# Softplus as one ScalarE function in a fused Mamba and feed-forward kernel

**Profile.** How to read it: one execution, slowest core, us unless ns; L and a number is a source line. 1 busy time by engine, 2 the same in 40 slices (tenths; PEclk the granted TensorE clock), 3 DMA queues, 4 the chain that set the end, 5 groups by cost and what they waited for, 6 DMA issues and landing times. The chain is left out here.

```text
span 2535.8 us, 34194 instructions
## 1 busy us (share of the span) xinstructions
PE 2013.4 (79%) x11908; PEld 1656.8 (65%) x11908; DVE 2000.3 (79%) x3556; ACT 1716.1 (68%) x3002; POOL 2110.9 (83%) x1509
## 2 busy tenths in 40 slices
PE   3476788888888888888788888878888888888766
PEld 1355576676766767676676767666766767676654
DVE  3377979888797979879797887879788887978850
ACT  3265586867767686776768677776867777686543
POOL 0399989898998989998998989898898988989840
PEclk8687999999999999999999999999999999999888
DMA  2302103030300304030130403022030302103000
GB/s 73 112 23 89 54 14 137 1 134 17 119 33 30 122 1 134 18 132 19 41 110 1 134 17 134 17 71 81 1 134 17 134 17 90 62 2 133 9 17 9
DMA packets 71534, 158.37 MB, mean 62 GB/s; under 512 B 11584, under 2 KB 37696, under 8 KB 71104
## 3 DMA queue, kind: packets, MB, share of 16 engines
q1 hardware_dynamic: 71360, 156.18, 18.0%
HBM read 146.71 MB, written 9.44 MB: 62 GB/s over the span
## 5 line engine op out<-in xcount | busy, mean ns | idle before, releaser
L1376 POOL TENSOR_TENSOR ring<-ws_sb,bcb 128x1024 f32<-128x1024 f32 x448 | 1069.5, 2394 | 10.1 <-DMA bcb<-rows 10.1
L1383 POOL TENSOR_TENSOR ring<-ring,bcb 128x1024 f32<-128x1024 f32 x368 | 868.6, 2362 | 154.6 <-DVE state L1091 154.6
L776 ACT ACTIVATE psum_da<-dt,a_sb 128x512 f32<-128x512 f32 x896 | 596.7, 684 | 242.1 <-DVE ring L1079 206.5
L1079 DVE TENSOR_TENSOR_SCAN ring<-psum_da,state,ring 128x512 f32<-128x512 f32 x532 | 652.0, 1267 | 12.3 <-ACT psum_da L776 10.0
L558 PE MATMUL psum_y<-ident,ring 128*128 128x128 f32 x4096 | 558.1, 286 | 71.4 <-POOL ring L1383 71.1
L558 PEld LDWEIGHTS psum_y<-ident,ring 128*128 128x128 f32 x4096 | 501.5, 149 | 158.6 <-POOL ring L1383 84.6
L1079 DVE TENSOR_TENSOR_SCAN psum_da<-psum_da,state,ring 128x512 f32<-128x512 f32 x252 | 323.2, 1282 | 60.9 <-POOL ring L1376 59.7
L590 PE MATMUL psum_f<-h_t,w_sb 128*128 128x256 f32 x1024 | 266.8, 411 | 44.1 <-DVE dt L1212 22.8
L590 PEld LDWEIGHTS psum_f<-h_t,w_sb 128*128 128x128 f32 x1024 | 204.1, 208 | 79.0 <-DVE dt L1212 26.1
L600 PE MATMUL psum_f<-w_sb,wide 128*128 128x257 f32 x1024 | 242.1, 388 | 16.9 <-ACT wide L922 16.9
L600 PEld LDWEIGHTS psum_f<-w_sb,wide 128*128 128x128 f32 x1024 | 191.2, 193 | 46.6 <-ACT wide L922 21.5
(11 more groups left out here) (197 smaller groups left out, 3261.8 us busy)
## 6 DMA issues: line engine op xcount, KB each, us to landing
bcb<-rows SPq DMA_DIRECT2D x224, 512.0 KB, 5.7
x_in<-x SPq DMA_DIRECT2D x16, 512.0 KB, 5.3
bcb<-rows SPq DMA_DIRECT2D x32, 256.0 KB, 4.3
x<-x SPq DMA_DIRECT2D x16, 512.0 KB, 3.7
out<-x SPq DMA_DIRECT2D x16, 512.0 KB, 2.8
w_sb<-w SPq DMA_DIRECT2D x2, 1024.0 KB, 8.5
w_in_sb<-w_in SPq DMA_DIRECT2D x1, 1024.0 KB, 5.4
rows<-soft SPq DMA_DIRECT2D x16, 64.0 KB, 1.6
```

The lines of the kernel that those rows point to most:

```text
L776: e.activation(dst, dt_of(c, m), ACT.Exp, scale=a_sb[:, m, 2 * i + a:2 * i + a + 1]).then_inc(s_da, 1)
L1079: e.tensor_tensor_scan(dst, in0, in1, 0.0 if first(c) else state[:, m, n:n + 1], ALU.mult, ALU.add).then_inc(s_scan, 1)
L1376: e.tensor_tensor(ring[:, p % RING, :, :], wb, bcb[:, 2 * i:2 * i + 2, 0, :], ALU.mult).then_inc(s_u, 1)
L1383: e.tensor_tensor(ring[:, p % RING, :, :], ring[:, p % RING, :, :], bcb[:, 2 * i:2 * i + 2, 1, :], ALU.mult).then_inc(s_p_pool, 1)
```

**Old kernel.**

| | before |
|---|---|
| median of 3 runs | 2536.71 us (2532.97 to 2538.55) |
| profiled execution, its own time | 2537.61 us |
| its span | 2535.8 us |
| PE busy | 2013.4 us (79%) |
| PE weight load busy | 1656.8 us (65%) |
| DVE busy | 2000.3 us (79%) |
| ACT busy | 1716.1 us (68%) |
| POOL busy | 2110.9 us (83%) |
| granted TensorE clock, mean | 0.928 |
| DMA | 158.37 MB, mean 62 GB/s |

**Task.**

```python
xz = einsum('bld,ed->ble', layernorm(x), W_in)      # 256 -> 2 * 512
x_path, z = split(xz, 2); x_path = silu(x_path)
ssm = einsum('ble,se->bls', x_path, W_x)            # B, C (16 each), dt_in, lam_in
Bn, Cn = rmsnorm(B_raw + B_bias), rmsnorm(C_raw + C_bias)
dt  = softplus(dt_in * W_dt[:, 0] + b_dt)           # (2, 4096, 512)
lam = sigmoid(lam_in)
angles = cumsum(mean(dt, -1)) * softplus(rope_freqs)
Br, Cr = rope(Bn, angles), rope(Cn, angles)
dA = exp(A * dt)                                    # 16 states per channel
u  = (1 - lam) * dt * dA * Bx_prev + lam * dt * Bx  # Bx = Br * x_path
h_t = dA_t * h_{t-1} + u_t;  y_t = sum_n(h_t * Cr_t)
y = (y + x_path * D) * silu(z);  x = x + layernorm(y @ W_out)
x = x + layernorm(ffn(layernorm(x)))  # LN, 256->1024, gelu, LN, 1024->256
```

**Patch.** ScalarE's Softplus function is applied once per channel group, straight from the bank of the projection into `dt`, four in a row in one step, followed by a preload of the table set with Exp and Ln. The Abs, Relu, Exp and Ln passes, DVE's addition and the bank uses `sec0` to `sec3` are gone; readers of `dt` now wait for the bank `dtp` to be read. The buffer `soft`, which the rows of B and C shared, becomes a buffer of those rows' own. Many entries of the step tables are moved, and the nine pairs of a block whose product DVE makes are other ones.

```diff
@@ -19,48 +19,44 @@
 MAGIC = float(1.5 * 2 ** 23)
 SCAN_TABLE = "natural_log_exp_and_others"
 
-DVE_PAIRS = ((3, 4), (2, 6), (4, 6), (1, 4, 5))
+DVE_PAIRS = ((3,), (2, 6), (1, 4, 6), (1, 3, 5))
 
 
 
 FILLS = (
...
 )
 
-SCRATCH = (
-    ("sec0", -16, 1), ("sec1", -15, 1), ("sec2", -15, 3), ("sec3", -14, 0),
-)
-
 PE_AT = {
-    "dn0": (54, 54, 55), "dn1": (63, 64, 65), "sq0": 56, "sq1": 65,
+    "dn0": (54, 54, 55), "dn1": (64, 64, 66), "sq0": 56, "sq1": 66,
 }
 ACT_AT = {
-    "fac_x": -23, "fac_bc": -13, "fac_attn": 42, "fac_ffn": 45, "fac_hid0": 58, "fac_hid1": 67, "fac_last": 68,
-    "norm_x": -23, "move_x": -21, "silu_x": -18, "lam": -13, "turned": -13, "qdiag": -5, "soft0": -17, "soft1": -17,
-    "soft2": -15, "soft3": -14, "sines": -12, "rows": -8, "diag0": 1, "diag1": 4, "w0": 2, "w1": 10, "w2": 21,
-    "w3": 24, "g0": 15, "g1": 21, "g2": 27, "g3": 35, "silu_z": 8, "attn_norm": 44, "ffn_norm": 46, "move_h": 48,
-    "up00": 49, "up01": 52, "up02": 52, "up03": 53, "gelu0": 53, "sq0": 56, "up10": 59, "up11": 60, "up12": 60,
-    "up13": 62, "gelu1": 62, "sq1": 66, "last_norm": 69,
+    "fac_x": -23, "fac_bc": -14, "fac_attn": 42, "fac_ffn": 46, "fac_hid0": 58, "fac_hid1": 67, "fac_last": 68,
+    "norm_x": -23, "move_x": -21, "silu_x": -18, "lam": -17, "turned": -13, "qdiag": -6, "soft": -15, "sines": -11,
+    "rows": -8, "diag0": 4, "diag1": 3, "w0": -1, "w1": 10, "w2": 19, "w3": 24, "g0": 15, "g1": 21, "g2": 27,
+    "g3": 35, "silu_z": 8, "attn_norm": 44, "ffn_norm": 47, "move_h": 48, "up00": 49, "up01": 51, "up02": 52,
+    "up03": 53, "gelu0": 53, "sq0": 56, "up10": 60, "up11": 60, "up12": 61, "up13": 60, "gelu1": 62, "sq1": 66,
+    "last_norm": 69,
 }
 DVE_AT = {
-    "nmr_x": -23, "nmr_attn": 43, "nmr_ffn": 46, "nmr_last": 69, "x_stats": -23, "ssm": -16, "dt0": -16, "dt1": -15,
-    "dt2": -14, "dt3": -13, "sums": -12, "cum": -12, "lambda": -8, "w0": -4, "q0": -1, "w1": 1, "q1": 2, "w2": 6,
-    "q2": 9, "w3": 15, "q3": 16, "blast": 21, "attn_stats": 42, "attn_sum": 45, "hid0": 57, "hid_out0": 58,
-    "hid1": 67, "hid_out1": 68, "last_stats": 68, "last_sum": 72,
+    "nmr_x": -23, "nmr_attn": 43, "nmr_ffn": 47, "nmr_last": 69, "x_stats": -23, "ssm": -16, "sums": -12, "cum": -12,
+    "lambda": -7, "w0": -4, "q0": -2, "w1": -2, "q1": 3, "w2": 7, "q2": 9, "w3": 14, "q3": 16, "blast": 24,
+    "attn_stats": 42, "attn_sum": 45, "hid0": 57, "hid_out0": 58, "hid1": 67, "hid_out1": 67, "last_stats": 67,
+    "last_sum": 72,
 }
 POOL_AT = {
-    "om": -10, "bc": -16, "scale_bc": -12, "angles": -13, "rope": -12, "hid0": 57, "hid1": 66,
+    "om": -10, "bc": -16, "scale_bc": -13, "angles": -13, "rope": -10, "hid0": 56, "hid1": 66,
 }
 SP_AT = {
-    "x": -29, "rows": -9, "pieces": -6, "blast": 19, "res": 49, "out": 80,
+    "x": -28, "rows": -7, "pieces": -5, "blast": 29, "res": 47, "out": 69,
 }
 
 
@@ -186,8 +182,7 @@
         bcb = sb("bcb", [P, NS, 2, TC])
         b_last = sb("b_last", [P, NS])
         b_cols = sb("b_cols", [P, NJ, 2])
-        soft = sb("soft", [P, TC])
-        rows_sb = soft
+        rows_sb = sb("rows_sb", [NROW, TC])
         late = sb("late", [P, 1])
 
         xs_sb = sb("xs_sb", [P, XS_SLOTS, TC])
@@ -236,7 +231,7 @@
         s_nmr = {n: semaphore("s_nmr_" + n) for n in ("x", "attn", "ffn", "last")}
         s_hid_var, s_ms, s_rms = semaphore("s_hid_var"), semaphore("s_ms"), semaphore("s_rms")
 
-        s_soft, s_om, s_before = semaphore("s_soft"), semaphore("s_om"), semaphore("s_before")
+        s_om, s_before = semaphore("s_om"), semaphore("s_before")
         s_lam_w, s_lam_q = semaphore("s_lam_w"), semaphore("s_lam_q")
         s_lam, s_ang, s_sin = semaphore("s_lam"), semaphore("s_ang"), semaphore("s_sin")
         s_bc, s_rows, s_bcols, s_diag = semaphore("s_bc"), semaphore("s_rows"), semaphore("s_bcols"), semaphore("s_diag")
@@ -253,10 +248,10 @@
         use, fills, uses = {}, [0] * 4, [0] * 4
         once = ("prep_w1", "prep_w2", "prep_bias", "prep_mean")
         at = sorted((STEPS * c + t, n, name, c, b)
-                    for n, (name, t, b) in enumerate(FILLS + SCRATCH)
+                    for n, (name, t, b) in enumerate(FILLS)
                     for c in range(1 if name in once else NCH))
         for _, n, name, c, b in at:
-            fills[b] += n < len(FILLS)
+            fills[b] += 1
             uses[b] += 1
             use[name, c] = (b, fills[b], uses[b])
 
@@ -308,7 +303,7 @@
         def wait_dt(w, k):
 
             if k > 0:
-                wait_read(w, f"sec{(k - 1) % KE}", (k - 1) // KE)
+                wait_read(w, "dtp", (k - 1) // KE)
 
 
         state_done, n_state = [], 0
@@ -845,25 +840,17 @@
                     read(e.activation(xs_of(c, m), ps[:, :], ACT.Silu), f"px{m}", c)
                 e.preload_act_table_set(SCAN_TABLE)
 
-            def softplus_a(c, m):
+            def softplus(c):
                 ps = after_full("dtp", c)
-                w.wait_ge(s_soft, KE * c + m)
-                w.wait_ge(s_rows_out, 16 * c)
-                step(e.activation(soft[:, :], ps[:, :], ACT.Abs, scale=w_dt_sb[:, m:m + 1], bias=b_dt_sb[:, m:m + 1]))
-                if KE * c + m >= DT_SLOTS:
-                    w.wait_ge(s_da, 2 * NP * (KE * c + m - DT_SLOTS + 1))
-                    wait_full(w, "dT3", (KE * c + m - DT_SLOTS) // KE)
-                ins = e.activation(dt_of(c, m), ps[:, :], ACT.Relu, scale=w_dt_sb[:, m:m + 1],
-                                   bias=b_dt_sb[:, m:m + 1])
-                if m == KE - 1:
-                    read(ins, "dtp", c)
-
-            def softplus_b(c, m):
-                after_step()
-                step(e.activation(soft[:, :], soft[:, :], ACT.Exp, scale=-1.0))
-                after_step()
-                ps = wait_free(w, f"sec{m}", c)
-                e.activation(ps[:, :], soft[:, :], ACT.Ln, bias=1.0).then_inc(s_soft, 1)
+                for m in range(KE):
+                    k = KE * c + m
+                    if k >= DT_SLOTS:
+                        w.wait_ge(s_da, 2 * NP * (k - DT_SLOTS + 1))
+                        wait_full(w, "dT3", (k - DT_SLOTS) // KE)
+                    ins = e.activation(dt_of(c, m), ps[:, :], ACT.Softplus, scale=w_dt_sb[:, m:m + 1],
+                                       bias=b_dt_sb[:, m:m + 1])
+                read(ins, "dtp", c)
+                e.preload_act_table_set(SCAN_TABLE)
 
             def move_h(c):
                 w.wait_ge(s_u_pe, min(KE * (c + 1) + 2, KE * NCH))
@@ -930,7 +917,7 @@
 
             def move_rows(c):
                 ps = after_full("rowt", c)
-                w.wait_ge(s_soft, KE * (c + 1))
+                w.wait_ge(s_rows_out, 16 * c)
                 read(e.copy(rows_sb[0:NROW, :], ps[0:NROW, :]), "rowt", c)
 
             e.preload_act_table_set(SCAN_TABLE)
@@ -995,10 +982,8 @@
                     move_h(c)
                 for c in due(s, ACT_AT["lam"]):
                     lam_exp(c)
-                for m in range(KE):
-                    for c in due(s, ACT_AT[f"soft{m}"]):
-                        softplus_a(c, m)
-                        softplus_b(c, m)
+                for c in due(s, ACT_AT["soft"]):
+                    softplus(c)
                 for c in due(s, ACT_AT["turned"]):
                     move_dt(c)
                 for c in due(s, ACT_AT["qdiag"]):
@@ -1207,10 +1192,6 @@
                 w.wait_ge(s_bc, c)
                 read(e.tensor_copy(ssm[:, :, :], ps[:, 0:NJ * NSSM].rearrange("p (j r) -> p j r", j=NJ)), "ssm", c)
 
-            def add_halves(c, m):
-                w.wait_ge(s_soft, KE * c + m + 1)
-                read(e.tensor_tensor(dt_of(c, m), dt_of(c, m), psum_f[use[f"sec{m}", c][0]][:, :], ALU.add), f"sec{m}", c)
-
             def sums_dt(c):
                 now, old = before[:, c % 2, :], before[:, 1 - c % 2, :]
                 if c >= 2:
@@ -1311,9 +1292,6 @@
 
                 if s == fill_at["prep_w1"]:
                     prepare_ffn()
-                for m2 in range(KE):
-                    for c in due(s, DVE_AT[f"dt{m2}"]):
-                        add_halves(c, m2)
                 for c in due(s, DVE_AT["ssm"]):
                     take_ssm(c)
                 for m2 in range(KE):
```

**After the run.** Faster: a run takes 1.6% less time than it did.

The changed kernel takes 2496.13 us (median of 4, 2489.96 to 2498.97) where the kernel before took 2534.84 us in the same comparison: a ratio of 0.9842, 95% interval 0.982 to 0.9863. The profiled execution has a span of 2488.1 us.

The account below looks back on a forecast made before the run. The prediction took GpSimd, 134.03 of 147.20 us per period, as the bound, so only its idle time could give a gain: 2.6 us per block over 16 blocks, 42 us, so 2537 - 42 = 2495 us, range 2450 to 2543.

Parts of the forecast that it names:

- ScalarE was the fullest engine of the stretch: In the second half of a block, ScalarE was said to be fullest: 24.72 of 27.00 us, VectorE 21.94, GpSimd 23.37.
- ScalarE 5.4 us less per block: ScalarE, per block: passes of 11.1 us removed, 3.1 us of passes and 2.6 us of table loads added.
- VectorE 2.7 us less per block, and about 1.5 us of waiting: VectorE, per block: four additions of 682 ns go, 2.7 us, with about 1.5 us of waiting in front of them.
- GpSimd's work unchanged, the gain out of its waits for scans: GpSimd, fullest over a whole period, keeps its work; gain comes only from its idle time, 2.6 us per block.
- Two or three of the five waits for scans lie where work is taken away: GpSimd's waits for VectorE's scans, 8.1 us in all: those two or three give back most of 2.6 us per block.
- the prediction's stretch: The second half of a block, 27.00 us long, where the prediction said the change acts.
- One microsecond from filling the wait ahead of the angles: GpSimd, ahead of the angles: one microsecond from scale_bc fills the wait, counted within the 2.6 us per block.
- The strongest counter: Softplus passes and loads, one 5.7 us row, outlast three buffered scans; VectorE stalls: about 2560 us; chance of slower 0.17.
- Moved steps and pairs might open new waits: Across the step tables, moved steps and pairs open new waits, part of the slower case losing 1.5 us per block.

**Why the prediction was right in its number and wrong in its place.**

**The cause.** The kernel went from 2534.84 to 2496.13 us since the one-pass Softplus and the new tables fit together, not since passes went away. With the Softplus alone the kernel took 2543.06 us (1.0034 of before), with the new steps and pairs around the old four-pass chain 2537.22 us (1.0027), and with both 2496.13 us (0.9842). A block has 32 steps, and the softplus of the next block is made in the stretch of steps 16 to 23. Counted from the scans' starts, the new tables take 3.8 us per block off the steps outside that stretch; they do that around the old chain too (4.2 us), but there the stretch itself pays 2.95 us back, and the start-up 15 us in all, and with the Softplus the stretch pays only 0.7 us. Added one after the other, the parts give +9 us (Softplus), -6 us (the projection of dt issued two steps later), -16 us (which nine products of a block VectorE makes) and -25 us (all other moved steps), -38 us in all. In the trace the gain is time in which GpSimd, the fullest engine of the whole block, waited for VectorE's scans: 9.5 us per block before, 9.8 us with the Softplus alone and 5.8 us after, and all of it went outside the stretch. Taken away from the finished kernel, the moved projection is worth 32 us and the pairs 31 us, so they help each other. Each of these numbers holds what the part did to TensorE's granted clock as well (0.928 before, 0.924 after, 0.913 to 0.921 in the kernels with the Softplus and only part of the rest), and the runs don't take that out.

**Why the passes were worth nothing where they stood.** ScalarE was the fullest engine of the stretch, 24.72 of 27.00 us, and the prediction opened with that. But the first half of the chain ran while VectorE waited 2 to 3 us for TensorE, which had the projection of dt ahead of the lambda_q product, and while ScalarE itself would have waited for TensorE: with the chain gone it sat idle for 7.19 us in front of its next copy. In blocks with the same pattern of granted clock, the Softplus alone took 146.8 us per block against 147.0 us. Where the projection comes late, the same passes do count: the old chain there costs 56 us more than the Softplus (2593.05 against 2537.44 us).

**Point by point.**

- *ScalarE 5.4 us less per block.* The busy time fell by 68.9 / 16 = 4.3 us. Passes of 0.776 us and loads of 1.283 us are what the prediction used; but passes in a row overlap at their ends, the four old ones take 2.62 us from start to start where the sum of their lengths is 2.77 us, so the sum counts too much.
- *VectorE 2.7 us less per block, and about 1.5 us of waiting.* 44.0 / 16 = 2.75 us of work. Right. The waits for the chain, 42.0 us in all, went too, but VectorE's waits for decay tiles rose from 12.2 to 81.3 us:

```profile
DVE ring L1079 <- ACT psum_da L776: 12.2, 31, 0.6
...
DVE ring L1064 <- ACT psum_da L771: 81.3, 39, 4.3
```

- *GpSimd's work unchanged, the gain out of its waits for scans, 42 us together with the wait for the angles.* In the trace GpSimd's waits for scans fell by 42.9 us, and the time by 38.7 us against 42. Right, to the size.
- *Two or three of the five waits for scans lie where work is taken away, and these give it back.* This is the step that failed. The five waits in one block of the kernel before:

```profile
1203.75 2.36 POOL L1383 TENSOR_TENSOR ring<-ring,bcb 128x1024 f32<-128x1024 f32 x1 [2.65 <-DVE state L1091]
1215.82 2.37 POOL L1383 TENSOR_TENSOR ring<-ring,bcb 128x1024 f32<-128x1024 f32 x1 [0.59 <-DVE state L1091]
1276.03 2.37 POOL L1383 TENSOR_TENSOR ring<-ring,bcb 128x1024 f32<-128x1024 f32 x1 [1.32 <-DVE state L1091]
1304.12 2.36 POOL L1383 TENSOR_TENSOR ring<-ring,bcb 128x1024 f32<-128x1024 f32 x1 [1.79 <-DVE state L1091]
1332.39 2.35 POOL L1383 TENSOR_TENSOR ring<-ring,bcb 128x1024 f32<-128x1024 f32 x1 [1.75 <-DVE state L1091]
```

  Two lie in the prediction's stretch from 1197 to 1224 us. With the Softplus alone both stayed:

```profile
1203.59 2.36 POOL L1361 TENSOR_TENSOR ring<-ring,bcb 128x1024 f32<-128x1024 f32 x1 [2.65 <-DVE state L1076]
1215.65 2.36 POOL L1361 TENSOR_TENSOR ring<-ring,bcb 128x1024 f32<-128x1024 f32 x1 [0.58 <-DVE state L1076]
```

  The long one stayed in the full change too, one step later (2.58 us). What went are the waits elsewhere: over 12 blocks, that in step 12 fell from 23.7 us to nothing, that in step 6 from 37.7 to 2.3 us with 17.1 us new in step 5, and those in steps 30 and 31 from 16.1 to 6.9 us. With the old pairs put back alone, that of steps 5 and 6 was 5.4 us per block again. In steps 16 to 23 GpSimd's waits for scans grew from 0.4 to 3.6 us per block, 2.6 of them the long one that had come in step 15. That the size came out right was luck of a guess: what two or three waits would give back was not worked out from any row.
- *One microsecond from filling the wait ahead of the angles.* Outside the first block that wait fell from 32.8 to 29.1 us over 15 blocks, a quarter of a microsecond each.
- *The strongest counter: the row of loads and passes stalls VectorE, and 1.5 us per block are lost.* The stall is real. In the changed kernel a scan waits 4.2 us for its decay tile behind the row, step 18 took 7.48 us against 4.46 us, and Relu in place of Softplus, with no table loads, ran in 2444.48 us, 52 us less. With the Softplus alone the kernel was slower, by 9 us, but at an equal granted clock the stall was made up in the steps around it. In the full change the moved projection and the tables outweigh it.
- *Moved steps and pairs might open new waits.* They were counted on the losing side only. They are where the gain is.
- *TensorE's clock.* The prediction has no term for it, and its effect is as large as the others: the same steps 20 to 23 of the changed kernel take 21.7 us at 2.4 GHz and 24.3 to 25.0 us with 6.8 us of them at 1.2 GHz, and only 3 of 13 blocks kept the full clock there, where all 13 did in the kernel before. Without that the stretch of the softplus would not have lost 0.7 us (40.97 us at the full clock, against 41.34 and 40.91 us before).

What stays open is which of the other moved steps carry the last 25 us; none was tried alone. The trace says where to look: GpSimd's wait for a scan in step 12 is there in all five kernels with the old steps, 13.9 to 23.7 us over 12 blocks, and in none with the new ones. What brings on the lower clock in steps 20 to 23 stays open too.

The table loads stand back to back with their neighbours: the load of 1.28 us starts where the decay tiles end (1194.52 us) and the first Softplus at 1195.82 us, 1.30 us later, in these rows of the kernel after.

```profile
1193.21 1.30 ACT L771 ACTIVATE psum_da<-dt,a_sb 128x512 f32<-128x512 f32 x2
...
1194.52 1.28 ACT L850 ACT_TABLE_LOAD   x1
...
1195.82 2.79 ACT L850 ACTIVATE dt<-psum_f,b_dt_sb,w_dt_sb 128x512 f32<-128x512 f32 x4
...
1198.62 1.28 ACT L853 ACT_TABLE_LOAD   x1
...
1201.37 2.46 DVE L1064 TENSOR_TENSOR_SCAN ring<-psum_da,state,ring 128x512 f32<-128x512 f32 x2 [4.20 <-ACT psum_da L771]
```

The Trainium skill, in "ScalarE: Activation LUTs", section "What ACT_TABLE_LOAD costs", gives a switch of sets as about 1283 ns for the load and about 1380 ns more for a drain. The load agrees; no drain shows ahead of or behind it here, and the measurement decides. In "ScalarE activation tables: per-element evaluation and per-set limits", section "What a function is on this engine", the Trainium skill says that an instruction with the same operands costs the same whichever table it reads; 776 ns for Softplus and 779 ns for Relu agree.

**What to carry to other kernels.**

Before pricing a removed pass, ask for the stretch which engine the waiting ends on, since the fullest engine can be working in another's shadow: here taking 16 ScalarE passes per block out and putting four and two table loads in gave 2543 us for 2534 us. A shorter chain can be worth what it lets move, so try the cheaper operation together with a later start of what feeds it, and put the work of engines that can share it (here the product pairs) elsewhere in the same trial. A function that needs its own table set paid two loads each time here, in a row that nothing could cut in two; compare what lies buffered ahead of the consumer (three decay tiles here) with the row's length. And before comparing step lengths of two kernels, sort the blocks by the granted clock: a difference of 1.6 us in a mean can be blocks at two levels and nothing else.

**What the runs showed that was not expected.**

Two table loads of 2.57 us per block cost 52 / 16 = 3.2 us of kernel time, more than their own length. It is not that a late scan delayed what followed it: in blocks where TensorE kept 2.4 GHz through the stretch the loads cost 1.9 us, and the rest goes with blocks in which it stood at 1.2 GHz for 3.4 or 6.8 us right behind the stall, in steps 20 to 23 (10 of 13 blocks with the loads, 5 of 13 without). And the choice of which nine of 32 products VectorE makes moved the time by 31 us, 1.2%.
